# Recommender tower, merged stages: order of requests, waits and evacuations at the joins of the attention stage

## The chip, the cores and the metric

One core of one Trainium2 chip runs the whole program. The metric is the device time of one execution in microseconds (us), lower is better. The kernel before has a median of 3190.04 us over 3 runs (3188.81 to 3190.05).

## The reference, cut to what matters

Input rows `x` (1024 x 2048) go through two encoders of the same shape, one for a real part (`er`) and one for an imaginary part (`ei`), then through an attention of 4 tokens per row, a complex product, an interference step, a measurement and three top layers. All of it is float32.

```python
def enc(W1, b1, g, be, W2, b2):
    h = gelu(_ln(x @ W1.T + b1, g, be))        # 1024 x 2048
    return (h @ W2.T + b2).reshape(1024, 4, 512)
sr, si = enc(er...), enc(ei...)                # "s", two halves
qr, kr, vr = sr @ Wq_r.T + bq_r, sr @ Wk_r.T + bk_r, sr @ Wv_r.T + bv_r
qi, ki, vi = ...                               # the same from si
ar = qr.kr + qi.ki ; ai = qi.kr - qr.ki        # 8 heads, 4 x 4 scores each
w = softmax(sqrt(ar**2 + ai**2 + 1e-8) / 8)
attn_r = (w @ vr) @ Wo_r.T + bo_r              # out_r, out_i: "o"
attn_i = (w @ vi) @ Wo_i.T + bo_i
R = attn_r @ int_Wr[n].T - attn_i @ int_Wi[n].T    # for each token n
I = attn_r @ int_Wi[n].T + attn_i @ int_Wr[n].T
...                                            # interference, measurement, top layers
```

Every matrix product is computed from a high and a low part of each operand, as three products of a reduced float32 type (`hi*hi + hi*lo + lo*hi`, the helper `mm3`, lines 41 to 43).

## The kernel before, in words

The program has five stages. Four of them stand in one block: the first encoder layer, the second encoder layer, the attention, and the interaction products (`R` and `I`). Each stage hands the next a dictionary `last` of functions, so that the end of one stage and the start of the next are written in one another's order on each engine. The fifth stage (`interference_and_top`) is a block of its own.

**Engines and order.** The order on every engine is written out by hand, and semaphores tie the engines together. TensorE (PE) does the products, ScalarE (ACT) makes each high part (from PSUM or from a loaded weight), VectorE (DVE) makes each low part. SyncE (SP) requests most DMAs, GpSimd (POOL) the others; a `wait_ge` on SyncE holds up every request behind it.

**End of the second encoder layer.** The last pass forms 4 PSUM banks of s over 16 weight tiles. SyncE requests these tiles (`before["load_w"]`, ring of 4), and after tile 4 the first four of twelve pieces of the q, k and v weights (`split.load`, line 669 ff., four slots in the tile `ri`, 512 KB a piece). ScalarE and VectorE turn pieces 0 and 1 into parts at tile 9 (`split.hi`, line 676, `split.lo`, line 680). After tile 8 SyncE requests block 0 of s. Behind the last tile stands `before["store"]()` (line 824), the eight stores of the last four banks of s, each waiting for its part; then the requests of pieces 4 to 11, of which piece j waits until piece j − 4 is turned.

**First block of the attention.** TensorE's `projections(0, True)` runs 8 products `j` of 24 matmuls of 256 columns; m = j // 2 is q_r, k_r, q_i, k_i, and each needs pieces up to 2m + 1 in both parts (`split.lo_done`). `values(0)` (48 matmuls of 512 columns) needs all twelve. ScalarE and VectorE turn pieces 2 to 5 right after the evacuation of s, then alternate: projections of m, two pieces.

**The attention loop** runs over 16 blocks of 64 rows (15 turns; the last block's end is taken over by the next stage). A turn on TensorE is scores of block i, projections of block i + 1, sums of block i, values of block i + 1. On SyncE it is `load_s(i + 1)`, four requests of 512 KB (two parts of the real half e = 0, two of the imaginary half e = 1), then `store_o(i)`, two stores of 1 MB. The readers of half e are the projections j = 4e to 4e + 3 and the value products j = 2e and 2e + 1. `val_done` counts the value products, four a block. The wait in `load_s` is (line 798)

```python
for e in range(2):
    if not (isinstance(b, int) and b == 0):
        sp.wait_ge(val_done, 4 * b)
```

**First unit of the interaction products.** While the last block's scores are picked and its softmax runs, TensorE does other work (`first_attn_products`, line 1242): the two bias rows (24 matmuls), then products of `wo` with the stored o of the first 8 blocks, `product(j)`, 12 matmuls of 512 columns each, j = 2·dt + e. After `product(2)` it waits for `bias_ready` 2, that is for VectorE's two copies of the bias rows (`copy_bias_rows`, line 1467, run while ScalarE takes the roots of the softmax), and transposes them into bank 0 (line 1260). VectorE adds them to `bo` (line 1477) and goes on to `spread_weights` (line 1064). Then come products 3, 4 and 5, the sums of the last block (line 908), and products 6, 7, 0 and 1, each waiting for VectorE's low part of the sums (`sums_lo`, line 1074), whose bank it takes.

ScalarE and VectorE evacuate the products in four steps (`attn_evacuate`, `attn_low`, lines 1327 to 1334 and 1412 to 1420), in the order dt = 1, 2, 3, 0, with the high and low parts of 12 weight pieces of `wint` between them (`weights_hi`, line 1316, `weights_lo`, line 1401): step 0, sums, step 1, pieces 0 to 3, step 2, pieces 4 to 7, step 3, pieces 8 to 11, and the low part of the last "both" (`both_to_lo`, line 1406). TensorE's `ri_products(0, 0)` multiplies DIFF, SUM and REAL in turn, 12 matmuls each. Its waits are

```python
if r == 0:
    pe.wait_ge(w_lo, 12 * n + 4 * (m + 1))
    if m == DIFF:
        pe.wait_ge(attn_lo, 8 * u + 7)
    elif m == SUM:
        pe.wait_ge(attn_lo, 8 * (u + 1))
        pe.wait_ge(both_raw, 4 * u + (4 if is_first else 1))
    else:
        pe.wait_ge(both_lo, 4 * (u + 1))
```

Of the kernel before, what the change touches and what calls it, by code (L numbers as in the profile page):

```python
# [706 lines left out]
def attention(nc, chip, t, block):  # L707
# [16 lines left out]
    with ExitStack() as mem:  # L724
# [57 lines left out]
        val_done = chip.sem("c_val_done")  # L782
# [10 lines left out]
        @block.sync  # L793
        def _(sp):
            def load_s(b):
                for e in range(2):
                    if not (isinstance(b, int) and b == 0):
                        sp.wait_ge(val_done, 4 * b)
                    for part in range(2):
                        sp.dma_start(s_and_q[:, 4 * e + 2 * part:4 * e + 2 * part + 2, 0, :].bitcast(F32),  # L800
                                     t["sT"][part, e, b].rearrange("p (c d) n q -> p c (d n q)", c=2))\
                            .then_inc(s_loaded[e], 16)

            def store_o(i):
                sp.wait_ge(sum_lo, 4 + 4 * (i + 1))
                for part in range(2):
                    sp.dma_start(t["oT"][part, i].rearrange("p n e d q -> p (n e d q)"),
                                 o[part][:, :, :, :, :].rearrange("p n e d q -> p (n e d q)").bitcast(F32))\
                        .then_inc(o_stored, 16)

            sp.sem_inc(o_stored, 32)
            for k in range(KT):
                before["load_w"](k)
                if k == 4:
                    sp.wait_ge(before["turned"], 64)
                    for j in range(4):
                        split.load(sp, j)
                if k == 8:
                    sp.wait_ge(before["w_used"], SECOND_LAYER - KT + 1)
                    sp.dma_start(bqk[:, :, :], t["bqk"]).then_inc(consts_loaded, 16)  # L820
                    for slot in range(4):
                        sp.wait_ge(t["s_stored"][slot], 32 * 2 * N)
                    load_s(0)
            before["store"]()
            for j in range(4, 12):
                split.load(sp, j)
            for slot in range(4, NB):
                sp.wait_ge(t["s_stored"][slot], 32 * (2 * N - 1))
            sp.wait_ge(t["s_last_stored"], 32 * DT)
            sp.wait_ge(split.lo_done, 12)  # L830
            for j in range(5):
                t["d_split"].load(sp, j)
            with sp.Fori(0, LAST) as i:
                load_s(i + 1)
                store_o(i)
            last["store_o"] = lambda: store_o(LAST)
# [270 lines left out]
def interaction_products(nc, chip, t, block):  # L1107
# [7 lines left out]
    with ExitStack() as mem:  # L1115
# [104 lines left out]
        @block.tensor  # L1220
        def _(pe):
            bank = chip.psum

            def attn_product(u, j):
                dt, e = j // 2, j % 2
                for kt in range(DT):
                    cols = slice(dt * P, (dt + 1) * P)
                    mm = mm3(pe, bank[:, j, :], wo[0][:, e, kt, cols], wo[1][:, e, kt, cols],
                             o[0][:, e, :, kt, :], o[1][:, e, :, kt, :], kt == 0, kt == DT - 1)
                mm.then_inc(attn_done, 1)  # L1230

            def attn_products(n, half):
                u = 2 * n + half
                for j in range(8):
                    if j < 2:
                        pe.wait_ge(o_loaded[j], 32 * (u + 1))
                    if j % 4 == 0:

                        pe.wait_ge(r_done, 4 * u + 3 + j // 4)
                    attn_product(u, j)  # L1240

            def first_attn_products():

                def product(j):
                    pe.wait_ge(o_loaded[j % 2], 32)
                    attn_product(0, j)

                for e in range(2):
                    pe.wait_ge(split.lo_done, 2 * e + 3)
                    pe.wait_ge(last["score_free"], SCORES + e + 1)  # L1250
                    for kt in range(DT):
                        mm = mm3(pe, bank[0:2, e, :], bv[0][:, e, kt, :], bv[1][:, e, kt, :],
                                 wo[0][:, e, kt, :], wo[1][:, e, kt, :], kt == 0, kt == DT - 1)
                    mm.then_inc(bias_done, 1)
                pe.wait_ge(last["score_free"], SCORES + 3)
                product(2)
                pe.wait_ge(bias_ready, 2)
                for e in range(2):
                    for dt in range(DT):
                        mm = pe.transpose(bank[:, 0, (e * DT + dt) * 2:(e * DT + dt) * 2 + 2],  # L1260
                                          bias_row[:, e, dt * P:(dt + 1) * P], t["ident"][0:2, 0:2])
                mm.then_inc(bias_done, 1)
                for j in (3, 4, 5):
                    pe.wait_ge(last["score_free"], SCORES + j + 1)
                    product(j)
                pe.wait_ge(bias_ready, 3)
                last["sums"]()
                for j, nth in ((6, 1), (7, 2), (0, 3), (1, 4)):
                    pe.wait_ge(last["sum_lo"], SUMS + nth)
                    product(j)  # L1270

            def ri_products(n, half, is_first=False):
                u = 2 * n + half
                for r in range(4):
                    if r >= 2:
                        pe.wait_ge(r_done, 4 * u + r - 2 + 5)
                    rows = slice(r * P, (r + 1) * P)
                    first = 4 * (r % 2)

                    for m in (DIFF, SUM, REAL):  # L1280
# [9 lines that stand above are left out]
                        for kt in range(DT):  # L1290
                            mm = mm3(pe, bank[:, first + m, :], attn[m][0][:, kt, rows], attn[m][1][:, kt, rows],
                                     w[m][0][:, kt, :], w[m][1][:, kt, :], kt == 0, kt == DT - 1)
                        mm.then_inc(ri_done, 1)

            first_attn_products()
            ri_products(0, 0, True)
            attn_products(0, 1)
            ri_products(0, 1)
            with pe.Fori(1, N) as n:
                for half in range(2):  # L1300
                    attn_products(n, half)
                    ri_products(n, half)

        @block.scalar
        def _(act):
# [43 lines left out]
            def first_unit():  # L1349
                attn_evacuate(0, 0, FIRST_ORDER)  # L1350
                last["sums_hi"]()
                attn_evacuate(0, 1, FIRST_ORDER)
                for piece in range(4):
                    weights_hi(0, piece)
                attn_evacuate(0, 2, FIRST_ORDER)
                for piece in range(4, 8):
                    weights_hi(0, piece)
                attn_evacuate(0, 3, FIRST_ORDER)

                act.wait_ge(t["o_stored"], 32 * (NBLK + 1))  # L1360
                for piece in range(8, 12):
                    weights_hi(0, piece)
                both_to_hi(0, DT - 1, FIRST_ORDER[-1])
                ri_evacuate(0)
# [22 lines left out]
        def _(dve):  # L1387
# [45 lines left out]
            def first_unit():  # L1433
                attn_low(0, 0, FIRST_ORDER)
                last["sums_lo"]()
                attn_low(0, 1, FIRST_ORDER)
                for piece in range(4):
                    weights_lo(0, piece)
                attn_low(0, 2, FIRST_ORDER)

                for piece in range(4, 8):
                    weights_lo(0, piece)
                attn_low(0, 3, FIRST_ORDER)

                dve.wait_ge(t["o_stored"], 32 * (NBLK + 1))
                for piece in range(8, 12):
                    weights_lo(0, piece)
                both_to_lo(0, DT - 1, FIRST_ORDER[-1])
                ri_rows(0, 0, True)
# [784 lines left out]
```

## Time and profile before

| what | value |
|---|---|
| median of 3 runs | 3190.04 us (3188.81 to 3190.05) |
| profiled execution, its own time | 3188.35 us |
| its span in the profile | 3186.8 us |
| mean granted TensorE clock | 0.979 |
| PE, DVE, ACT, POOL busy | 95%, 46%, 31%, 7% |
| instructions | 42189 |
| DMA | 323.17 MB, mean 101 GB/s |

The profile is one execution. "Granted clock" is TensorE's clock as a share of its full 2.4 GHz. Times in the rows are microseconds from the start of the span. A timeline row gives start, duration, engine, line of the kernel, instruction, output <- inputs, shapes and the count of merged instructions; in brackets the idle time of the engine ahead of it and what ended it. SPq is SyncE's queue: its rows last as long as the requests (with the waits between merged ones), not as long as the transfers. Matmuls are pipelined, so the next one starts before the end of the one shown; the distance of two starts tells the rate.

### The profile page before, as it was taken

How to read it: one execution, taken by the hardware profiler on the slowest of the kernel's cores; microseconds unless marked ns; L12 is line 12 of the kernel's file. 1: busy time of each engine (PE TensorE's matmuls, PEld its weight loads, DVE VectorE, ACT ScalarE, POOL GpSimd, SP SyncE). 2: the span in 40 equal slices, each digit the busy share in tenths (PEclk: the TensorE clock that was granted, in tenths of full speed). 3: DMA queues.
4: the chain of work that ended last, by engine and by line, in shares of the span. 5: the costliest groups of instructions: out<-in, count | busy, mean ns of one | idle time of the engine just before them, and what ended most of it. 6: DMA issues, size and time to landing. Idle time of an engine off the chain costs nothing. (4 is left out here: it accounts for less than half of the span.)

```text
span 3186.8 us, 42189 instructions
## 1 busy us (share of the span) xinstructions
PE 3033.9 (95%) x16336; PEld 2541.2 (80%) x16336; DVE 1471.0 (46%) x2392; ACT 992.1 (31%) x1606; POOL 214.9 (7%) x283
## 2 busy tenths in 40 slices
PE   9999999999999999999999999999899999488886
PEld 7888888888788888888899999999788887256565
DVE  3222222222532135113566766677733442788882
ACT  3111111112621135113334333343422231534432
POOL 4000000000101121012000000000000000000000
PEclk9999999999999999999999999999999999799998
DMA  5222222222643345247422222222524331401100
GB/s 176 77 79 79 76 79 79 76 72 81 211 113 99 102 145 154 71 103 211 143 106 79 79 105 105 104 77 95 206 99 161 130 116 62 146 33 55 58 8 7
DMA packets 147166, 323.17 MB, mean 101 GB/s; under 512 B 22785, under 2 KB 55569, under 8 KB 140945
## 3 DMA queue, kind: packets, MB, share of 16 engines
q1 hardware_dynamic: 121072, 231.85, 21.8%
q0 software_dynamic: 26016, 90.28, 9.4%
q8 instruction: 50, 0.82, 0.1%
q14 instruction: 28, 0.22, 0.0%
HBM read 219.31 MB, written 102.76 MB: 101 GB/s over the span
## 5 line engine op out<-in xcount | busy, mean ns | idle before, releaser
L41 PE MATMUL psum<-w_hi,x_hi 128*128 128x512 f32 x1152 | 449.6, 390 | 7.9 <-DVE w_lo L211 7.9
L42 PE MATMUL psum<-w_lo,x_hi 128*128 128x512 f32 x1152 | 449.4, 390 | 0.0
L43 PE MATMUL psum<-w_hi,x_lo 128*128 128x512 f32 x1152 | 449.4, 390 | 0.0
L41 PE MATMUL psum<-h_hi,w_hi 128*128 128x512 f32 x1024 | 401.7, 392 | 4.0 <-DVE s_lo L526 3.2
L42 PE MATMUL psum<-h_lo,w_hi 128*128 128x512 f32 x1024 | 399.9, 390 | 0.0
L43 PE MATMUL psum<-h_hi,w_lo 128*128 128x512 f32 x1024 | 399.7, 390 | 0.0
L211 DVE TENSOR_TENSOR w_lo<-w_raw,w_hi 128x512 fp32r<-128x512 f32 x144 | 99.1, 693 | 558.7 <-ACT w_hi L176 558.5
L499 DVE TENSOR_TENSOR w_lo<-w_raw,w_hi 128x512 fp32r<-128x512 f32 x176 | 121.4, 692 | 449.2 <-ACT w_hi L437 448.3
L41 PE MATMUL psum<-s_and_q,wc 128*128 128x256 f32 x1024 | 292.7, 286 | 10.7 <-issue 5.3
L42 PE MATMUL psum<-s_and_q,wc 128*128 128x256 f32 x1024 | 291.1, 284 | 0.0
L43 PE MATMUL psum<-s_and_q,wc 128*128 128x256 f32 x1024 | 291.0, 284 | 0.0
L176 ACT ACTIVATE w_hi<-w_raw 128x512 fp32r<-128x512 f32 x144 | 90.8, 631 | 601.7 <-PE psum L43 601.7
L437 ACT ACTIVATE w_hi<-w_raw 128x512 fp32r<-128x512 f32 x176 | 110.6, 630 | 476.4 <-PE psum L43 461.5
L41 PEld LDWEIGHTS psum<-w_hi,x_hi 128*128 128x128 f32 x1152 | 216.8, 188 | 52.8 <-DVE x_lo L226 7.9
L42 PEld LDWEIGHTS psum<-w_lo,x_hi 128*128 128x128 f32 x1152 | 216.7, 188 | 45.1
L43 PEld LDWEIGHTS psum<-w_hi,x_lo 128*128 128x128 f32 x1152 | 216.7, 188 | 45.0
L41 PEld LDWEIGHTS psum<-h_hi,w_hi 128*128 128x128 f32 x1024 | 193.0, 188 | 45.4 <-issue 3.6
L43 PEld LDWEIGHTS psum<-h_hi,w_lo 128*128 128x128 f32 x1024 | 192.9, 188 | 40.2
L42 PEld LDWEIGHTS psum<-h_lo,w_hi 128*128 128x128 f32 x1024 | 192.9, 188 | 39.3
L41 PEld LDWEIGHTS psum<-s_and_q,wc 128*128 128x128 f32 x1024 | 197.6, 193 | 13.8 <-issue 6.9
L42 PEld LDWEIGHTS psum<-s_and_q,wc 128*128 128x128 f32 x1024 | 197.6, 193 | 0.0
L43 PEld LDWEIGHTS psum<-s_and_q,wc 128*128 128x128 f32 x1024 | 197.6, 193 | 0.0
(239 smaller groups left out, 5295.5 us busy)
## 6 DMA issues: line engine op xcount, KB each, us to landing
w_raw<-in_w SPq DMA_DIRECT2D x320, 256.0 KB, 2.6
s_and_q<-sT_scratch SPq DMA_DIRECT2D x64, 512.0 KB, 5.6
y_scratch<-y_rows POOLq DMA_DIRECT2D x64, 256.0 KB, 2.3
z<-y_scratch POOLq DMA_DIRECT2D x16, 1024.0 KB, 7.6
oT_scratch<-o_hi SPq DMA_DIRECT2D x16, 1024.0 KB, 3.9
oT_scratch<-o_lo SPq DMA_DIRECT2D x16, 1024.0 KB, 5.8
oT_hi<-oT_scratch SPq DMA_DIRECT2D x16, 1024.0 KB, 10.3
oT_lo<-oT_scratch SPq DMA_DIRECT2D x16, 1024.0 KB, 12.2
```

The costliest lines, as they stand in the source:

```text
L41: pe.matmul(out, a_hi, b_hi, start=start, stop=False)
L42: pe.matmul(out, a_hi, b_lo, start=False, stop=False)
L43: return pe.matmul(out, a_lo, b_hi, start=False, stop=stop)
L176: act.activation(w_hi[:, k % RING, :], w_raw[:, k % RING, :], ACT.Copy).then_inc(w_hi_done, 1)
L211: dve.tensor_tensor(w_lo[:, k % RING, :], w_raw[:, k % RING, :], w_hi[:, k % RING, :].bitcast(F32), ALU.subtract).then_inc(w_lo_done, 1)
L437: act.activation(w_hi[:, k % RING, :], w_raw[:, k % RING, :], ACT.Copy).then_inc(w_hi_done, 1)
L499: dve.tensor_tensor(w_lo[:, k % RING, :], w_raw[:, k % RING, :], w_hi[:, k % RING, :].bitcast(F32), ALU.subtract).then_inc(w_lo_done, 1)
```

## The change

There are four edits.

1. `load_s`: the wait ahead of the requests of half e is for `4 * b - 2 + 2 * e` value products instead of `4 * b` for both, so the real half waits for the second value product of the block before and the imaginary half for the fourth.
2. SyncE requests weight pieces 4 and 5 ahead of the last stores of s instead of behind them.
3. TensorE runs `product(3)` ahead of the transposes of the bias rows instead of behind them.
4. ScalarE and VectorE run step 3 of the evacuation of the first unit ahead of weight pieces 4 to 7 instead of behind them.

```diff
--- before.py
+++ after.py
@@ -795,7 +795,7 @@
             def load_s(b):
                 for e in range(2):
                     if not (isinstance(b, int) and b == 0):
-                        sp.wait_ge(val_done, 4 * b)
+                        sp.wait_ge(val_done, 4 * b - 2 + 2 * e)
                     for part in range(2):
                         sp.dma_start(s_and_q[:, 4 * e + 2 * part:4 * e + 2 * part + 2, 0, :].bitcast(F32),
                                      t["sT"][part, e, b].rearrange("p (c d) n q -> p c (d n q)", c=2))\
@@ -821,8 +821,10 @@
                     for slot in range(4):
                         sp.wait_ge(t["s_stored"][slot], 32 * 2 * N)
                     load_s(0)
+            for j in (4, 5):
+                split.load(sp, j)
             before["store"]()
-            for j in range(4, 12):
+            for j in range(6, 12):
                 split.load(sp, j)
             for slot in range(4, NB):
                 sp.wait_ge(t["s_stored"][slot], 32 * (2 * N - 1))
@@ -1254,13 +1256,15 @@
                     mm.then_inc(bias_done, 1)
                 pe.wait_ge(last["score_free"], SCORES + 3)
                 product(2)
+                pe.wait_ge(last["score_free"], SCORES + 4)
+                product(3)
                 pe.wait_ge(bias_ready, 2)
                 for e in range(2):
                     for dt in range(DT):
                         mm = pe.transpose(bank[:, 0, (e * DT + dt) * 2:(e * DT + dt) * 2 + 2],
                                           bias_row[:, e, dt * P:(dt + 1) * P], t["ident"][0:2, 0:2])
                 mm.then_inc(bias_done, 1)
-                for j in (3, 4, 5):
+                for j in (4, 5):
                     pe.wait_ge(last["score_free"], SCORES + j + 1)
                     product(j)
                 pe.wait_ge(bias_ready, 3)
@@ -1353,9 +1357,9 @@
                 for piece in range(4):
                     weights_hi(0, piece)
                 attn_evacuate(0, 2, FIRST_ORDER)
+                attn_evacuate(0, 3, FIRST_ORDER)
                 for piece in range(4, 8):
                     weights_hi(0, piece)
-                attn_evacuate(0, 3, FIRST_ORDER)
 
                 act.wait_ge(t["o_stored"], 32 * (NBLK + 1))
                 for piece in range(8, 12):
@@ -1438,9 +1442,9 @@
                     weights_lo(0, piece)
                 attn_low(0, 2, FIRST_ORDER)
 
+                attn_low(0, 3, FIRST_ORDER)
                 for piece in range(4, 8):
                     weights_lo(0, piece)
-                attn_low(0, 3, FIRST_ORDER)
 
                 dve.wait_ge(t["o_stored"], 32 * (NBLK + 1))
                 for piece in range(8, 12):
```

## Rows read from the trace of the kernel before

**Rows 1.** The page, part 1: busy time of each engine over the span.
```profile
PE 3033.9 (95%) x16336; PEld 2541.2 (80%) x16336; DVE 1471.0 (46%) x2392; ACT 992.1 (31%) x1606; POOL 214.9 (7%) x283
```

**Rows 2.** Waits of TensorE, whole span: total us, times, longest us.
```profile
PE psum L41 <- DMA s_and_q<-sT_scratch: 4.9, 7, 1.2
```

**Rows 3.** Timeline of TensorE, first join: start, us, instruction [idle before it].
```profile
1533.67 0.28 PE L41 MATMUL psum<-s_and_q,wc 128*128 128x256 f32 x1
...
1545.07 0.28 PE L43 MATMUL psum<-s_and_q,wc 128*128 128x256 f32 x1
1550.65 0.55 PE L41 MATMUL psum<-s_and_q,wc 128*128 128x256 f32 x1 [5.31 <-issue]
...
1564.04 0.39 PE L41 MATMUL psum<-wc,s_and_q 128*128 128x512 f32 x1
```

**Rows 4.** Timeline of TensorE, second join.
```profile
2259.78 0.66 PE L1260 MATMUL psum<-ident,rr 2*128 2x2 f32 x8 [3.38 <-DVE rr L1467]
...
2270.30 3.73 PE L908 MATMUL psum<-wt,v 128*128 128x128 f32 x32
2274.19 0.50 PE L41 MATMUL psum<-oT_hi,wo_hi 128*128 128x512 f32 x1 [0.16 <-DVE o_lo L1074]
...
2284.99 0.39 PE L43 MATMUL psum<-oT_hi,wo_lo 128*128 128x512 f32 x1
2289.27 0.77 PE L41 MATMUL psum<-wi_diff_hi,attn_r_hi 128*128 128x512 f32 x1 [3.88 <-DVE attn_r_lo L1412]
...
2297.73 0.39 PE L41 MATMUL psum<-wi_real_hi,attn_sum_hi 128*128 128x512 f32 x1
```

**Rows 5.** Windows: stretch, us, PE busy (x), PEclk, DMA share, GB/s.
```profile
1550.00:1552.00 2.00, 1.34 (x6) 0.50 0.79 266
2254.00:2258.00 4.00, 2.40 (x11) 1.00 0.15 47
2290.00:2294.00 4.00, 4.00 (x11) 0.50 1.10 349
```

**Rows 6.** Timeline of SyncE's DMA requests, first join.
```profile
1505.21 12.89 SPq L368 DMA_DIRECT2D w_raw<-in_w  x7
...
1541.01 14.14 SPq L672 DMA_DIRECT2D ri<-in_wqkv  x8
```

**Rows 7.** Timeline of ScalarE, first join.
```profile
1546.93 1.06 ACT L676 ACTIVATE wc<-ri 128x1024 fp32r<-128x1024 f32 x1 [10.47 <-DMA ri<-in_wqkv]
...
1555.25 1.06 ACT L676 ACTIVATE wc<-ri 128x1024 fp32r<-128x1024 f32 x1 [0.20 <-DMA ri<-in_wqkv]
```

**Rows 8.** Timeline of VectorE, first join.
```profile
1548.02 2.54 DVE L680 TENSOR_TENSOR wc<-ri,wc 128x1024 fp32r<-128x1024 f32 x2 [10.12 <-ACT wc L676]
...
1560.30 2.36 DVE L680 TENSOR_TENSOR wc<-ri,wc 128x1024 fp32r<-128x1024 f32 x2
```

**Rows 9.** Timeline of SyncE's DMA requests, attention loop.
```profile
1796.99 2.77 SPq L800 DMA_DIRECT2D s_and_q<-sT_scratch  x4
...
2234.30 0.35 SPq L807 DMA_DIRECT2D oT_scratch<-o_hi  x1
```

**Rows 10.** Timeline of TensorE, one turn of the attention loop.
```profile
1804.00 0.38 PE L41 MATMUL psum<-s_and_q,wc 128*128 128x256 f32 x1 [1.24 <-DMA s_and_q<-sT_scratch]
```

**Rows 11.** DMA issues: tensors, queue, count, KB each, median us to landing.
```profile
s_and_q<-sT_scratch SPq DMA_DIRECT2D x64, 512.0 KB, 5.6
oT_lo<-oT_scratch SPq DMA_DIRECT2D x16, 1024.0 KB, 12.2
```

**Rows 12.** Timeline of VectorE, second join.
```profile
2264.33 2.50 DVE L1064 TENSOR_TENSOR wt<-wgt_t,mask 128x512 f32<-128x512 f32 x4
...
2272.74 5.67 DVE L1074 TENSOR_TENSOR o_lo<-psum,o_hi 64x512 fp32r<-64x512 f32 x8 [4.00 <-ACT o_hi L953]
...
2283.50 0.69 DVE L1412 TENSOR_TENSOR attn_r_lo<-rr,attn_r_hi 128x512 fp32r<-128x512 f32 x1
...
2286.03 2.49 DVE L1401 TENSOR_TENSOR wi_sum_lo<-wi_raw_sum,wi_sum_hi 128x512 fp32r<-128x512 f32 x4
```

## The prediction

> **What bounds the kernel now.** I began with the page: TensorE is busy for 95% of the span and no other engine comes near it [rows 1]. So a wait of another engine is worth nothing here unless TensorE stands behind it, and the list of TensorE's own waits was the second view. Of the stretches that the diff touches it holds one inside the attention loop, 4.9 us in seven of fifteen turns, for the DMA of s [rows 2]; the others are single gaps at the two joins, so the third view was the timeline there. At the first join (second encoder layer to attention) TensorE stops after 96 matmuls of the first projections and stands for 5.31 us [rows 3]. At the second join (attention to interaction products) it stops three times, for 3.38, 0.16 and 3.88 us [rows 4].
>
> The reader should see a second price beside each gap. The windows show the granted clock at 0.50, which is 1.2 of 2.4 GHz, after the 5.31 us gap and after the 3.88 us gap, and at 1.00 in busy stretches [rows 5]. In the first projections at full clock 95 steps take 11.40 us, 0.12 us each; the 96 matmuls behind the gap take 13.39 us instead of 11.5 [rows 3]: 1.9 us lost to the clock. A 512-column matmul takes 0.23 us at full clock (47 steps in 10.80 us) [rows 4]; the 24 from 2289.27 to 2297.73 take 8.46 us instead of 5.5, which is 2.9 us lost, and the 36 with the transposes from 2259.78 to 2270.30 take 10.52 us instead of 8.9, 1.6 us lost [rows 4].
>
> **First join: two pieces requested earlier.** The projections of m = 2 need pieces 4 and 5 in both parts. SyncE requests them behind the eight last stores, at 1541.01; the requests before those stores end at 1518.10 (1505.21 + 12.89) [rows 6]. The slots of pieces 4 and 5 are free by then, since pieces 0 and 1 were turned during tile 9. ScalarE gets piece 4 only at 1546.93, after 10.47 us idle [rows 7], and VectorE ends both at 1550.56 (1548.02 + 2.54) [rows 8], where TensorE resumes. After the change they are requested near 1518, 23 us earlier, and turned straight after pieces 2 and 3, by about 1540.5; TensorE wants them at 1545.2. The stores are not held up, as SyncE has nothing to do there but wait for them.
>
> What is late next: pieces 6 and 7 take the place of 4 and 5 at the head of the requests at 1541.01, so I let them land and be turned at the same moments, by 1550.56. TensorE wants them after 48 more matmuls, at 1550.95, so they just fit. Then come pieces 10 and 11, wanted at 1545.19 + 11.5 = 1556.7. VectorE runs today three pairs of pieces and three evacuations in the 12.28 us from 1548.02 to 1560.30 [rows 8]; the pairs take 7.3, so an evacuation with what lies around it takes about 1.65. Afterwards only two of each stand between pieces 6, 7 and pieces 10, 11: 4.9 + 3.3 = 8.2 us, so the last pair starts at 1556.25 and ends at 1558.6. Their data keep up: piece 9, requested when piece 5 was turned at 1550.56, was read at 1555.25 [rows 7], and piece 11 has the same schedule. So TensorE stops for 1.9 us at 1556.7 and begins the value products at 1558.6, where today it is 1564.04 [rows 3]. **Gain 5.4 us.** Bounds: 3.5 if the new gap brings the low clock (that costs the 1.9 above), 0 if pieces 6 and 7 land 5 us later than 4 and 5 did, 7.3 if there is no new gap. I take 5.4, as each VectorE term has its row.
>
> **Attention loop: halves of s.** Today all four requests wait for the fourth value product, and the projections need the real half 5.8 us later (1796.99 to the end of the scores, 1804.00 − 1.24) [rows 9, 10], while one transfer takes 5.6 us at the median [rows 11]. The race is lost about every second time. The diff lets the real half go after the second value product, 24 matmuls or 5.5 us earlier, so it has 11.3 us; the imaginary half is wanted 96 matmuls behind the real one, so it has more than it needs. The waits of 4.9 us go [rows 2], and the first matmul behind a wait took 0.38 instead of 0.28 [rows 3, 10], seven times 0.1. **Gain 5.5 us.** The register arithmetic for the new threshold runs on SyncE, which waits anyway. What the request now meets: SyncE's queue has store_o in front, requested at 2234.30 in the last turn [rows 9], about 1 us before the new request. That puts 2 MB of stores ahead of 1 MB. No row shows this stack; the ends are 5.6 us (undisturbed half) and 12.2 us (the last kind of four stacked loads of 1 MB) [rows 11]. I take 8 to 9, since 3 MB stand here and not 4, which is inside 11.3. Bounds of the term: +8 us (12.2 − 11.3 = 0.9 lost in each of 15 turns is 13.5, less the 5.6 that stand there now) to −5.6.
>
> The Trainium skill's page "DMA: Bandwidth & Descriptors", section "Queues, rings and completion order", speaks against this edit: a completion increment lands only behind every earlier write of its DMA engine. By it the real half can't be reported before the stores ahead of it are in memory, so the loop's term would be bound by the sum of both and the early request worth less. No run here shows it yet; the third rival carries it.
>
> **Second join: bias rows later, evacuations earlier.** Today product 2 ends near 2256.2 and the transposes wait until VectorE has copied the bias rows, at 2259.78 [rows 4]. Product 3, 12 matmuls or 2.75 us, moves into this gap. It reads the imaginary half of o, whose loads are over: the DMA share is 0.15 from 2254 to 2258 [rows 5]. The copies wait on nothing that product 3 delays, so the transposes stay at 2259.8, half a microsecond after it, and VectorE's addition of the bias and its spreading of the weights stay too. Behind them stand two products instead of three, at full clock: 2259.8 + 0.6 + 5.5 = 2265.9 for the start of the sums, against 2270.30: 4.4 us. The first weights are ready by 2265.0, and the fourth by 2266.83 [rows 12], in time for each sum. Next is VectorE: its first subtraction from the sums follows their start by 2.44 us (2272.74) [rows 12], so 2268.3, but the weights and the first attn_low hold it until 2268.7. Its chain runs 4.0 us earlier, product 6 starts at 2270.2 (2274.19 − 4.0), and TensorE ends the four products at 2281.2.
>
> Then the tail. VectorE needs 2.53 us for one attn_low (2283.50 to 2286.03) and 2.40 for four weight pieces [rows 12]. In today's order the last attn_low starts at 2288.43 and lets TensorE go at 2289.27. Moved 4.0 earlier and in front of pieces 4 to 7 it starts at 2282.0 and frees the DIFF product at 2282.8: a gap of 1.6 us instead of 3.88. DIFF ends at 2285.6. SUM now waits for pieces 4 to 7: 2282.0 + 2.53 + 2.40 = 2286.95, a new gap of 1.4. REAL waits for pieces 8 to 11 and the last both_to_lo (0.7): 2290.1 to 2290.3, another 0.5. REAL starts today at 2297.73 [rows 4]. **Gain 7.4 us**, of which 4.4 is the low clock that no longer comes. If it comes once more it costs 1.6, if as today 2.9; bounds 4 to 8. ScalarE keeps ahead: its part of the sums ends 1 us before VectorE's, and it has the shorter instruction for each.
>
> **Sum.** 5.4 + 5.5 + 7.4 = 18.3 us. Behind both joins TensorE runs with no gap worth naming until the next stage, which starts from the last store of this one, so the time is passed through. The profiled execution took 3188.35 us (span 3186.8), 1.7 below the median of 3190.04; it becomes 3170.0 and the median 3171.7.
>
> **Rivals.** 0.2%, 6.4 us, is about what a measurement of this kernel can tell from no change.
> 1. *The low clock comes in the new gaps* (1.9 us at the first join; 1.6 and 1.4 close together at the second). For it: the three gaps from 3.38 us up all have it [rows 3, 4]. Against: these are shorter. Costs 1.9 + 1.6: 3175. Chance 0.17.
> 2. *The wait moves on to pieces 6 and 7.* For it: they are the first behind 2 MB of stores, with 0.4 us to spare. If they come as late as a whole gap the first join gives nothing: 3177. Chance 0.08.
> 3. *The stores ahead swallow the early request* (the skill's rule): the half lands 11.6 us after its request, as close to its need as now; the loop gives nothing: 3177. Chance 0.10.
> 4. *Slower.* The same place at a higher price. The half behind the stores lands L us after its request and each of 15 turns loses L − 11.3. The joins gave 12.8 and the loop's 5.5 is spent first, so the point of decision for slower by over 0.2% is 15(L − 11.3) = 24.7, L = 12.95; at 13.2 the time is 3200. The nearest row is 12.2, which gives no change. Chance 0.03; no change, with L near 12.2 or with the edits' effect absent (pieces 4 and 5 not in fact waiting for the stores), 0.07.
>
> My forecast has 0.55. It covers 3168 to 3175; the rivals 1 to 3 lie at 3175 to 3177 and up to 3180 with their spread. The range is 3167 to 3180. Faster: 0.55 + 0.17 + 0.08 + 0.10 = 0.90.
>
> **What would show it.** In the changed profile: pieces 4 and 5 requested near 1518; no TensorE gap at the fifth projection, one of some 2 us ahead of the value products; no wait for s in the loop, and the real half requested right behind store_o; the transposes preceded by a gap under 1 us; the sums 4 us earlier relative to the loop's end; gaps of 1.6 and 1.4 us around DIFF at a granted clock of 1.00. A wait for s in most turns, or a clock of 0.50 behind the new gaps, would prove me wrong in that part.

## The result, and the profile after

The changed kernel takes 3168.14 us (median of 4 runs, 3166.71 to 3169.69) against 3190.05 us for the kernel before (median of 4, 3188.81 to 3191.59). The medians lie 21.9 us apart. The comparison's own ratio is 0.9925, 95% interval 0.9913 to 0.9937: on 3190 us that is 20.1 to 27.8 us less. Its profiled execution took 3166.71 us, its span is 3165.2 us, 21.6 less than before. In a later comparison (c2 below) the ratio was 0.9932 (0.9918 to 0.9945). The forecast was 3171.7, a gain of 18.3 us, with a range from 3167 to 3180. The median of 3168.14 lies inside that range, just above its low end; the ratio, on 3190.04 us, gives 3166.1, below it. The sign holds and the waits went as forecast, but the gain is larger. Part of the difference is the term of the attention loop, which was too small; the rest stays open.

First the waits of TensorE from 1500 to 2320 us in the changed kernel: who waited for whom, total us, times, longest us.

```profile
PE psum L41 <- DVE picked L1018: 1.7, 2, 1.3
PE psum L41 <- DVE wc L680: 1.6, 1, 1.6
PE psum L41 <- DVE attn_r_lo L1416: 1.5, 1, 1.5
PE psum L41 <- DVE wi_sum_lo L1405: 1.4, 1, 1.4
PE psum L41 <- DVE w_lo L499: 0.5, 2, 0.3
PE psum L41 <- DVE o_lo L1076: 0.4, 1, 0.4
```

The wait for s [rows 2] is gone. So are the 5.31 us ahead of the fifth projection [rows 3] and the 3.38 and 3.88 us of the second join [rows 4]. In their place stand the new waits that the forecast named: 1.6 us for the last weight pieces, 1.5 ahead of DIFF and 1.4 ahead of SUM. This list names only the larger gaps; the section on the prediction comes back to that.

SyncE's requests in the changed kernel (start, us, instruction):

```profile
1516.69 0.90 SPq L672 DMA_DIRECT2D ri<-in_wqkv  x2
...
1539.39 10.26 SPq L672 DMA_DIRECT2D ri<-in_wqkv  x6
...
1606.55 0.34 SPq L807 DMA_DIRECT2D oT_scratch<-o_lo  x1
...
1607.46 2.03 SPq L800 DMA_DIRECT2D s_and_q<-sT_scratch  x2
```

Pieces 4 and 5 leave at 1516.69, against 1541.01 before [rows 6]. The last two rows are from the loop: the real half of s is asked for at 1607.46, 0.9 us behind the second store of o. The four requests now last 6.42 us, since the imaginary half waits for two more value products. How long a request takes to land depends on its place. Here are the two requests of the real half in one turn before (1796.99) and in one turn of the changed kernel (1783.15), with the median of the two in us:

```profile
s_and_q<-sT_scratch SPq DMA_DIRECT2D x2, 512.0 KB, 5.0
```

```profile
s_and_q<-sT_scratch SPq DMA_DIRECT2D x2, 512.0 KB, 7.6
```

ScalarE and VectorE at the first join:

```profile
1533.01 3.89 ACT L676 ACTIVATE wc<-ri 128x1024 fp32r<-128x1024 f32 x4
...
1545.74 1.06 ACT L676 ACTIVATE wc<-ri 128x1024 fp32r<-128x1024 f32 x1 [6.72 <-DMA ri<-in_wqkv]
```

```profile
1546.83 2.47 DVE L680 TENSOR_TENSOR wc<-ri,wc 128x1024 fp32r<-128x1024 f32 x2 [6.11 <-ACT wc L676]
...
1554.62 2.35 DVE L680 TENSOR_TENSOR wc<-ri,wc 128x1024 fp32r<-128x1024 f32 x2
```

Pieces 2 to 5 are turned in one go at 1533. The idle time ahead of a piece moved on to piece 6, and shrank from 10.47 [rows 7] to 6.72 us. VectorE's last pair starts 7.8 us behind the pair of pieces 6 and 7 (forecast 8.2) and ends at 1556.97, where TensorE resumes.

TensorE at both joins:

```profile
1557.02 0.51 PE L41 MATMUL psum<-wc,s_and_q 128*128 128x512 f32 x1 [1.61 <-DVE wc L680]
...
2243.70 0.47 PE L41 MATMUL psum<-oT_hi,wo_hi 128*128 128x512 f32 x1 [0.46 <-DVE picked L1018]
...
2246.64 0.65 PE L1264 MATMUL psum<-ident,rr 2*128 2x2 f32 x8
...
2252.80 3.40 PE L910 MATMUL psum<-wt,v 128*128 128x128 f32 x29
...
2256.94 0.50 PE L41 MATMUL psum<-oT_hi,wo_hi 128*128 128x512 f32 x1 [0.41 <-DVE o_lo L1076]
...
2269.60 0.47 PE L41 MATMUL psum<-wi_diff_hi,attn_r_hi 128*128 128x512 f32 x1 [1.48 <-DVE attn_r_lo L1416]
...
2274.03 0.50 PE L41 MATMUL psum<-wi_sum_hi,attn_i_hi 128*128 128x512 f32 x1 [1.42 <-DVE wi_sum_lo L1405]
...
2277.13 0.47 PE L41 MATMUL psum<-wi_real_hi,attn_sum_hi 128*128 128x512 f32 x1
```

And VectorE at the second join (the second row is the low part of the sums, the third the last evacuation step, the fourth pieces 4 to 7):

```profile
2247.27 0.22 DVE L1050 TENSOR_REDUCE total<-ex 128x16 f32<-128x64 f32 x1 [0.32 <-ACT ex L962]
...
2255.51 5.66 DVE L1076 TENSOR_TENSOR o_lo<-psum,o_hi 64x512 fp32r<-64x512 f32 x8
...
2268.77 0.68 DVE L1416 TENSOR_TENSOR attn_r_lo<-rr,attn_r_hi 128x512 fp32r<-128x512 f32 x1
...
2271.48 2.49 DVE L1405 TENSOR_TENSOR wi_sum_lo<-wi_raw_sum,wi_sum_hi 128x512 fp32r<-128x512 f32 x4
```

Measured from the first score matmul of the last block (2240.69 before, 2227.53 after), the sums start 4.3 us earlier and REAL 7.4 us earlier than in [rows 4]; the forecast had 4.4 and 7.4. The clock, stretch by stretch (us, PE busy, PEclk, DMA share, GB/s):

```profile
1557.00:1559.00 2.00, 1.98 (x8) 1.00 0.24 55
2270.00:2274.00 4.00, 2.60 (x12) 1.00 1.03 344
2274.00:2278.00 4.00, 3.91 (x16) 1.00 1.10 352
```

PEclk is 1.00 at the new gaps, where it was 0.50 behind the old ones [rows 5].

To add this up for many executions I cut the span at matmuls that every version has: the first projection, the first score matmul of the first and of the last block, the first REAL matmul, and the first and last matmul of the last stage. Between them lie the stretches of this table, which leaves out the rest of the interaction products, 427 us from the first REAL matmul to the last stage, the same within 0.4 us in all twelve (us; the row "before" in full, the others as difference to it; every row is one profiled execution).

| execution | ahead | first join | loop | second join | last stage |
|---|---|---|---|---|---|
| before | 1525.79 | 41.65 | 665.37 | 57.04 | 457.78 |
| changed | −1.30 | −5.43 | −6.27 | −7.44 | −0.93 |
| before, again (c1) | −1.89 | +0.58 | +0.89 | −0.18 | +4.76 |
| changed, again (c2) | −0.38 | −5.17 | −6.27 | −7.47 | +0.91 |
| e1 | −1.64 | −5.28 | +1.45 | −7.47 | +3.26 |
| e2 | +0.12 | +0.40 | −6.27 | −7.45 | +2.55 |
| e3 | +1.10 | −5.27 | −6.27 | −1.99 | +2.43 |
| e4 | +0.20 | −5.49 | −6.27 | −4.48 | +1.94 |
| e5 | −0.45 | −6.17 | −6.27 | −7.42 | +2.38 |
| e6 | −0.74 | −5.37 | −6.27 | −7.48 | +1.77 |
| e7 | +1.56 | −5.34 | −6.27 | −7.44 | +0.87 |
| e8 | +0.41 | −5.53 | −6.27 | −7.45 | +1.54 |

The first two rows of differences read: the joins and the loop account for 19.1 of the 21.6 us, and 2.2 lie in code that the change does not touch (the ones left, 0.2, are in what the table leaves out).

### The profile page after: what moved, and what is told of

The parts are those of the page before. It is cut to its first block and busy times, and to the rows that moved or that the text cites. A ratio compares the mean times of both kernels' runs of the same rounds, so it can differ in the third digit from the quotient of the medians.

```text
span 3165.2 us, 42189 instructions
## 1 busy us (share of the span) xinstructions
PE 3022.1 (95%) x16336; PEld 2531.5 (80%) x16336; DVE 1470.2 (46%) x2392; ACT 992.0 (31%) x1606; POOL 214.6 (7%) x283
```

## The experiments

Four experiments undo one edit each, to see whether the terms stand apart. The edits are those of the change, reversed.

**e1, the old wait for s.**

```diff
-                        sp.wait_ge(val_done, 4 * b - 2 + 2 * e)
+                        sp.wait_ge(val_done, 4 * b)
```

> The changed kernel with the old wait for all four requests of s. Theory (the four terms stand apart, each worth what its stretch of the trace shows): the loop and nothing else gives back 6.2 us, so about 16 us faster than before; waits of TensorE for s return in about half of the turns, 0.4 to 1.4 us each. Rival (part of the 21.6 us is not from the joins but from the moved transfers of s, which disturb the stages behind less): the stretches ahead of the first join and behind the second lose 1 to 2 us as well, and the kernel is 13 to 14 us faster than before.

Measured: 3179.33 us, ratio 0.996 (0.9947 to 0.9974). Its wait of TensorE for s (total us, times, longest):

```profile
PE psum L41 <- DMA s_and_q<-sT_scratch: 6.9, 11, 1.2
```

The loop gives back 7.7 us, not 6.2, and the list has waits in 11 turns, where it had 7 in the first profile. The joins keep their times. So the term stands apart, but it has no fixed size. On the whole kernel the gain is 12.8 us (8.3 to 16.9), where the theory had 16 and the rival 13 to 14. The stretch ahead did not get longer, but the last stage did, by 4.2 us against the first changed profile. It took 457.8, 461.1 and 462.5 us in the three executions with the old wait and 456.9 to 460.3 in the nine others. These overlap, so a small effect of the old wait on that stage is neither shown nor excluded.

**c1, the kernel before once more**, no edit.

> The kernel before, once more. Theory (the race of the real half of s against the scores is decided anew in each execution): the fifteen turns of the attention loop take another time than the 665.4 us of the first profile, between 660 and 668, while the first join and the second join repeat theirs within 0.3 us. Rival (the loop's loss is fixed by the program): 665.4 within 0.3. Ratio to before 1.000 within 0.001.

Measured: ratio 1.0003 (0.9994 to 1.0012). The same wait:

```profile
PE psum L41 <- DMA s_and_q<-sT_scratch: 6.3, 12, 0.9
```

The loop took 666.3 us, 0.9 more than in the first profile: three executions with the old wait stand at 665.4, 666.3 and 666.8. All nine with an earlier request stand at 659.1. The expectation of 0.3 us for the joins missed by a little, the first join was 0.6 longer. The last stage took 4.8 us more with the same code.

**c2, the changed kernel once more**, no edit.

> The changed kernel, once more. Theory (19.3 us of the gain lie in the joins and the loop and repeat; the 2.3 us outside them vary from execution to execution): the loop and both joins repeat within 0.3 us, the last stage takes 457 to 461 us. Rival (the stages outside gain from the change too): the last stage takes 456.9 us and the stretch ahead of the first join 1524.5 us, as in the first profile, within 0.3.

Measured: 3169.41 us, ratio 0.9932 (0.9918 to 0.9945). Loop and second join repeat within 0.03 us, the first join within 0.3. The last stage took 458.7 us and the stretch ahead 1525.4, both outside what the rival allowed. So those 2.2 us of the first profile did not repeat, and I do not count them as the change's.

**e2, pieces 4 and 5 behind the stores.**

```diff
-            for j in (4, 5):
-                split.load(sp, j)
             before["store"]()
-            for j in range(6, 12):
+            for j in range(4, 12):
                 split.load(sp, j)
```

> The changed kernel with pieces 4 and 5 requested behind the last stores again. Theory: the first join gives back 5.6 us (gap of 5.3 us ahead of the fifth projection, then about 7 us at a granted clock of 0.50, no gap ahead of the value products), the loop keeps its gain; about 16 us faster than before. Rival (the half of s requested early meets the late pieces' traffic, so edits 1 and 2 only pay together): the first turn of the loop waits for s too, 1 us or more.

Measured: 3177.55 us, ratio 0.9953 (0.9939 to 0.9967). The gap and the low clock behind it come back, in a TensorE row and two windows:

```profile
1550.73 0.55 PE L41 MATMUL psum<-s_and_q,wc 128*128 128x256 f32 x1 [5.26 <-issue]
```

```profile
1551.00:1553.00 2.00, 2.00 (x11) 0.50 0.91 268
1553.00:1555.00 2.00, 2.00 (x11) 0.50 0.67 193
```

The first join gives back 5.8 us, the loop nothing.

**e3, product 3 behind the transposes, early evacuation kept.**

```diff
                 product(2)
-                pe.wait_ge(last["score_free"], SCORES + 4)
-                product(3)
                 pe.wait_ge(bias_ready, 2)
...
-                for j in (4, 5):
+                for j in (3, 4, 5):
```

> The changed kernel with product 3 behind the transposes again and the early evacuation kept. Theory: a gap of 3.4 us ahead of the transposes and the low clock behind it return, the sums start 4.4 us later, VectorE's chain 4.0 us later; the REAL product starts 3.8 us later than in the changed kernel: 18 us faster than before. Rival (the early evacuation alone carries the second join, product 3 only fills time that VectorE's chain takes anyway): under 1 us lost.

Measured: 3174.98 us, ratio 0.9944 (0.993 to 0.9957). The second join gives back 5.5 us where 3.8 were expected. The transposes wait 3.32 us as in [rows 4], but the clock stays low from 2250 to 2256:

```profile
2249.45 1.01 PE L1262 MATMUL psum<-ident,rr 2*128 2x2 f32 x8 [3.32 <-DVE rr L1469]
```

```profile
2250.00:2252.00 2.00, 2.00 (x9) 0.50 0.03 8
2252.00:2254.00 2.00, 2.00 (x7) 0.50 0.00 0
2254.00:2256.00 2.00, 2.00 (x6) 0.50 0.00 0
2256.00:2258.00 2.00, 2.00 (x10) 1.00 0.00 0
```

From the transposes to the sums, at 2261.34, it takes 11.9 us where full clock needs 8.9. That is 3.0 us lost, against 1.6 behind the same gap before [rows 4]. The 1.4 more and the 3.8 expected make 5.2 of the 5.5. The profiled execution took 3178.32 us and was the slowest of five (median 3174.98), so the 5.5 is one sample, and perhaps a high one.

**e4, the last evacuation step behind pieces 4 to 7, product 3 kept.**

```diff
                 attn_evacuate(0, 2, FIRST_ORDER)
-                attn_evacuate(0, 3, FIRST_ORDER)
                 for piece in range(4, 8):
                     weights_hi(0, piece)
+                attn_evacuate(0, 3, FIRST_ORDER)
...
                 attn_low(0, 2, FIRST_ORDER)
-                attn_low(0, 3, FIRST_ORDER)
                 for piece in range(4, 8):
                     weights_lo(0, piece)
+                attn_low(0, 3, FIRST_ORDER)
```

> The changed kernel with the last evacuation step behind pieces 4 to 7 again and product 3 kept early. Theory: one gap of 3.9 us ahead of DIFF and about 7 us of low clock behind it instead of gaps of 1.5 and 1.4 at full clock; REAL starts 3.4 us later than in the changed kernel: 18 us faster than before. Rival (VectorE's chain ends at the same time in both orders, so the order of its pieces is worth nothing but the gap's name): under 1 us lost, and the clock stays at 1.00.

Measured: 3173.88 us, ratio 0.9942 (0.9929 to 0.9956). One gap of 3.88 us ahead of DIFF, and its first matmul takes 0.76 us:

```profile
2273.49 0.76 PE L41 MATMUL psum<-wi_diff_hi,attn_r_hi 128*128 128x512 f32 x1 [3.88 <-DVE attn_r_lo L1416]
```

```profile
2274.00:2278.00 4.00, 4.00 (x11) 0.50 1.10 348
```

REAL starts 3.0 us later than in the changed kernel (expected 3.4). VectorE's chain is equally long in both orders: the last low part ahead of REAL ends 49.3 us after the block's first score matmul here and 49.4 in the changed kernel. There REAL follows the chain; here it follows TensorE, which starts DIFF only when the last evacuation step is done. The 24 matmuls from 2273.49 to REAL at 2281.53 take 8.0 us, where full clock needs 5.5. So some 2.5 of the 3.0 us are the low clock, and without it the order would be worth about 0.4 (an estimate: 44.5 + 5.5 = 50.0 us instead of 49.6). The rival was right that the chain ends at the same time, and wrong on the clock and on the time lost.

**e5, pieces 6 and 7 in the middle of the stores**, to see what bounds the first join now.

```diff
-            before["store"]()
-            for j in range(6, 12):
+            before["store"](slice(0, 2))
+            for j in (6, 7):
+                split.load(sp, j)
+            before["store"](slice(2, 4))
+            for j in range(8, 12):
                 split.load(sp, j)
```

> The changed kernel with pieces 6 and 7 requested after the fourth of the eight last stores instead of after the eighth. Theory (what is late now at the first join is the head of the requests behind the stores, and VectorE's chain that starts with it): pieces 6 and 7 are read 2 to 4 us earlier, the gap of 1.6 us ahead of the value products goes, the values start 1.3 to 1.9 us earlier. Rival (the transfers share one pool, so pieces pulled forward push pieces 8 and 9 back by as much): the values start at the same time, within 0.4 us.

Measured: 3170.15 us, ratio 0.9934 (0.992 to 0.9948). SyncE's requests (pieces 6 and 7, one of the stores, pieces 8 to 11), ScalarE's pieces 6 and 8, and TensorE's first value product:

```profile
1536.24 1.49 SPq L672 DMA_DIRECT2D ri<-in_wqkv  x2
...
1538.88 4.10 SPq L386 DMA_DIRECT2D sT_scratch<-s_hi  x1
...
1544.06 2.29 SPq L672 DMA_DIRECT2D ri<-in_wqkv  x4
```

```profile
1541.87 1.06 ACT L676 ACTIVATE wc<-ri 128x1024 fp32r<-128x1024 f32 x1 [1.95 <-DMA ri<-in_wqkv]
...
1549.70 1.06 ACT L676 ACTIVATE wc<-ri 128x1024 fp32r<-128x1024 f32 x1 [4.01 <-DMA ri<-in_wqkv]
```

```profile
1557.19 0.51 PE L41 MATMUL psum<-wc,s_and_q 128*128 128x512 f32 x1 [0.87 <-DVE wc L680]
```

Piece 6 is read at 1541.87, 8.74 us behind the first projection instead of 13.52. But ScalarE then idles 4.01 us for piece 8, and the gap ahead of the values only shrinks from 1.6 to 0.87. The values start 0.7 to 1.0 us earlier: the answer lies between theory and rival. Most of what is pulled forward is pushed back behind it. That is not only a matter of shared transfers: the request of one store alone lasts 4.10 us here, and SyncE comes to the pieces behind the stores 10.9 us after the first projection, where the changed kernel does so after 7.2 (1539.39 and 1532.22). On the whole kernel this can't be told from c2.

**e6, the bias rows copied by ScalarE ahead of the root.**

```diff
-        bias_row = rr[0:2, :, :]
+        bias_row = ri[0:2, 0, :, :]
...
             for j in range(5):
                 split.hi(act, j)
+            for e in range(2):
+                act.wait_ge(bias_done, e + 1)
+                act.activation(bias_row[:, e, :], bank[0:2, e, :], ACT.Copy).then_inc(bias_ready, 1)
             last["roots"]()
...
-            last["softmax"](copy_bias_rows)
+            last["softmax"](None)
```

> The changed kernel with the two copies of the bias rows on ScalarE, ahead of its square root, into a free tile, instead of on VectorE during the root. Theory (the second join is bound by VectorE's chain from the softmax to the last low part): the chain is shorter by the copies less the root it covers, 0.9 us, and REAL starts 0.9 us earlier; the transposes follow product 3 with no gap. Rival (TensorE's own work and waits bind it): REAL moves by less than 0.3 us.

Measured: 3170.0 us, ratio 0.9931 (0.9918 to 0.9945). REAL starts 0.04 us earlier: the theory missed. VectorE's rows from the root to the sum of exponentials (idle before, releaser) say why:

```profile
2246.37 0.22 DVE L1045 TENSOR_REDUCE top<-mag 128x16 f32<-128x64 f32 x1 [0.32 <-ACT mag L960]
...
2247.93 0.22 DVE L1050 TENSOR_REDUCE total<-ex 128x16 f32<-128x64 f32 x1 [1.09 <-ACT ex L962]
```

Between ScalarE's root and its exponential stands a table load:

```profile
2246.35 1.28 ACT L962 ACT_TABLE_LOAD   x1
```

VectorE is free earlier for the maximum, but then stands 1.09 us for ScalarE's exponential instead of 0.32 (2247.27 in the rows above). From the squared magnitudes to the sum it takes 2.1 us either way (2245.14 to 2247.27, and 2245.82 to 2247.93 here): ScalarE's root, table load and exponential set this stretch, and the copies had been hidden in it.

**e7, half of the advance.**

```diff
-                        sp.wait_ge(val_done, 4 * b - 2 + 2 * e)
+                        sp.wait_ge(val_done, 4 * b - 1 + e)
```

> The changed kernel with the real half of s requested after the third value product of the block before (2.8 us earlier than in the kernel before, not 5.6). Theory (a race with a fixed need: landing takes 8 us at most, and 5.8 + 2.8 = 8.6 us are there): the loop takes the same 659.1 us as with the full advance, within 0.3, with no wait for s. Rival (the real half is only just in time even with the full advance, because the stores of o ahead of it hold it): waits for s return in some turns and the loop takes over 660 us.

Measured: 3169.62 us, ratio 0.9931 (0.9917 to 0.9944). The loop takes 659.1 us, no wait for s. The DMA rows of the changed kernel and of this one (queue, count, KB, median us to landing):

```profile
s_and_q<-sT_scratch SPq DMA_DIRECT2D x64, 512.0 KB, 5.9
oT_scratch<-o_lo SPq DMA_DIRECT2D x16, 1024.0 KB, 6.8
```

```profile
s_and_q<-sT_scratch SPq DMA_DIRECT2D x64, 512.0 KB, 5.2
oT_scratch<-o_lo SPq DMA_DIRECT2D x16, 1024.0 KB, 6.2
```

So 2.8 us suffice: both parts of the real half are there 6.0 to 7.1 us after the first request, where 8.6 are allowed. The store of o's low part, with a load right behind it, lands after 6.8 us in the changed kernel and 6.2 here; in c1, with no load near, it is 5.8.

**e8, copies on ScalarE and product 3 behind the transposes.**

The edits of e6, and product 3 as in e3.

> The changed kernel with product 3 behind the transposes again, and with the bias rows copied by ScalarE ahead of the root. Theory (product 3 was worth 5.4 us only because the copies sat behind VectorE's picks): the copies are ready when product 2 ends, the transposes start with no gap, the clock stays at 1.00 and REAL starts when it does in the changed kernel, within 0.3 us. Rival (the transposes themselves, or a table load on ScalarE, hold TensorE ahead of the products): a gap of 2 us or more stays and REAL is over 2 us later.

Measured: 3170.88 us, ratio 0.9934 (0.992 to 0.9947). TensorE's rows:

```profile
2244.90 0.65 PE L1262 MATMUL psum<-ident,ri 2*128 2x2 f32 x8
...
2245.72 0.47 PE L41 MATMUL psum<-oT_hi,wo_hi 128*128 128x512 f32 x1 [0.17 <-DMA oT_lo<-oT_scratch]
...
2254.00 3.73 PE L910 MATMUL psum<-wt,v 128*128 128x128 f32 x32
...
2258.64 0.50 PE L41 MATMUL psum<-oT_hi,wo_hi 128*128 128x512 f32 x1 [0.91 <-DVE o_lo L1076]
```

The transposes follow product 2 with no gap, and REAL starts when it does in the changed kernel, within 0.02 us. So e3's 5.5 us were the price of one wait, that of TensorE for two copies placed late on VectorE, and not of product 3's place as such. With either remedy the second join ends where VectorE's chain ends.

## Why the prediction came out too small

- **First join, 5.4 us.** Right: 5.2 to 5.5 in the eight executions that have edit 2 as it stands. The steps behind it hold too: pieces 6 and 7 took the place of 4 and 5 and just fitted, VectorE's chain let TensorE wait 1.6 us (forecast 1.9).
- **Second join, 7.4 us.** Right in sum (7.4 to 7.5), and in its gaps. The split was off: undoing product 3 cost 5.5, undoing the evacuation 3.0, where my steps had 3.8 and 3.4. The two costs make 8.5 and not 7.4, so they do not simply add. The difference is in the low clock: behind the gap ahead of the transposes it cost 1.6 us in the kernel before and 3.0 in e3. Of e4's 3.0 some 2.5 are the clock, so most of what the early evacuation is worth is that it leaves no gap of 3.9 us. One statement was wrong and cost nothing: I said the loads of o were over when product 3 starts. It waits 0.46 us there (2243.70 above). The row names a pick of VectorE, but the last load of o landed at 2243.57, and e1, e2 and e4 name the DMA of o for such a wait of 0.5 to 0.7 us. The transposes had 0.5 us to spare.
- **Attention loop, 5.5 us: the step that failed.** I took its size from the list of waits of one execution, 4.9 us "in seven of fifteen turns" [rows 2], plus 0.7. The mechanism was right, the size was not: the same stretch gave 6.3 us in that execution, 7.2 and 7.7 in two others. Two things were wrong. First, the list leaves out small gaps. With an early request every turn, from first score matmul to first score matmul, takes 43.94 us. In the kernel before 12 of the 15 turns are longer by 0.1 to 1.3 us. Seven of them hold the listed 4.9 us, and five have gaps of about 0.1 us, 0.5 together, that the list does not name. A slower start behind the waits, some 0.07 us a turn, makes the last 0.9. Second, the size differs from one execution to the next, and the profile at hand had the smallest of three; their mean is 7.1.
- **Why the race was lost so often.** I set one median landing of 5.6 us against the 5.8 us that were there. That median mixes both halves. The real half is complete only with its second part, 0.8 us behind the first, and in the kernel before this came 5.5 to 6.9 us after the first request. So the race was lost in most turns, not in every second one.
- **The new place of the request.** In the changed kernel the real half is complete 8.7 us after its first request in 14 of 15 turns (5.5 in the turn with no store ahead), against 5.5 to 6.9 before: the stores ahead cost it 2 to 3 us. My 8 to 9 was right, and 11.3 us were there. The Trainium skill's page "DMA: Bandwidth & Descriptors", section "Queues, rings and completion order", has it that a completion increment lands only behind every earlier write of its DMA engine. The trace agrees with that order: the first part of the real half lands 1.35 us or more behind the store of o's low part in each of these turns. Whether only the completion waited, or the data too, no run separates.
- **The range.** With 7.1 for the loop the terms give 19.9 and 3170.1. So the loop's term explains 1.6 of the 3.6 us by which the medians beat the forecast. The range left only 4.7 us under the forecast. The stages that nobody touched scatter by more than that on their own: 457 to 463 us for the last one and 1523.9 to 1527.4 for the stretch ahead, in twelve executions. The profile of before stood 1.7 us under its median. What puts the medians 21.9 us apart rather than 19.9 is not settled. In c2 and e5 to e8, which have all four gains, the medians lie 20.3 to 22.9 us below those of the kernel before, so some 2 us may well be real: a larger mean loss in the loop than three profiles show, or something in the stages that nobody touched. The interval of c2, 17.6 to 26.2, holds both values.
- **The rivals.** The low clock came behind none of the new gaps (0.4 to 1.7 us) in any of the executions of the changed kernel and its variants; where it stood, in e2, e3 and e4, it stood behind the gap that the experiment brought back. Pieces 6 and 7 did not become the wait. No turn waits behind the stores.

## What to carry to other kernels

A wait that is long in some turns of a loop and short in others is a race. Price it from the lengths of the turns, because a list of waits can leave out the small ones, and from several executions. Compare the time that is there with the landing of the last part that is needed, and not with a median over all requests. It may take less than the dependences allow to remove it: here half of the advance did. Where an engine's chain sets the end of a join, put first in it what frees the engine behind; here that saved little work and one stretch of low clock. And before a chain is shortened, look whether another engine's chain runs beside the part taken out.

## What the runs showed of the hardware

- At the two joins gaps of 3.3 to 5.3 us of TensorE were each followed by a granted clock of 0.50, single gaps of 1.3 to 1.7 us never. The loss behind gaps of one length differed: 1.6 us after 3.38 us before, 3.0 us after 3.32 us in e3, where the clock stayed low for 6.8 us instead of 3.4.
- A store of 1 MB landed after 5.8 us at the median alone, 6.2 with a load requested 3.3 us behind it, and 6.8 with one 0.9 us behind it.
- A pair of loads of 512 KB, the second requested 0.8 us behind the first, was complete 5.2 to 6.9 us after the first request with the last store requested 6 us ahead, and 8.7 us after it with the second of two stores of 1 MB requested 0.9 us ahead.
- The last stage, with the same code and data, took 456.9 to 462.5 us in twelve executions. Its cause was not tried.
